# Recurrence and ternary feed-forward as one program with one fixed order per engine

### Which function is being tuned?

```python
# recurrence
xp = jnp.einsum('btd,ed->bte', x, W_in)
dt = jax.nn.softplus(jnp.einsum('btd,hd->bth', xp, W_dt) + b_dt)
a = jnp.exp(dt[..., None] * -jnp.exp(log_A))
ys[t] = a[t] * ys[t - 1] + xh[t]          # an associative scan in the reference
y = jnp.einsum('btd,ed->bte', ys, W_out)
# ternary feed-forward; each weight: s = mean(|w|), q = clip(round(w / s), -1, 1) * s
h1, h3 = x @ w1q.T, x @ w3q.T
y = (jax.nn.silu(h1) * h3) @ w2q.T
```

### What does the change do?

The two programs become one, `layer0_phase`, and no barrier stands between them. The feed-forward's tiles take fixed addresses, most of which lie on tiles of the recurrence that are dead by then, and its products use the PSUM banks of the recurrence. On each engine the work of all blocks, up to the end of the feed-forward's first group, is written out as one fixed list of steps in place of loops; later groups keep their loops. Norms of the recurrence go tile by tile, with tile loads and stores. The output product isn't copied to SBUF by ScalarE any more: statistics and norm read it in PSUM (`ysrc`). The small steps of softplus, the rest of `W_in` and the scales go from VectorE to GpSimd. Weights of the first group are loaded once the last absolute sum is done. The table with exp and ln is loaded at the start (`preload_act_table_set`).

```diff
 class BlockNorm:
+    def ysrc(self, b, t):
+        return self.y_from(TPB * b + t) if self.y_from else self.yt(b, t)
...
     def y_norm(self, act, b, tiles=range(TPB)):
         act.wait_ge(self.sem("y_shift"), TPB * b + tiles[-1] + 1)
         for t in tiles:
-            act.activation(self.yt(b, t), self.yt(b, t), ACT.Identity, bias=self.sh[:, t, :],
+            act.activation(self.yt(b, t), self.ysrc(b, t), ACT.Identity, bias=self.sh[:, t, :],
                            scale=self.r[:, t, :]).then_inc(self.sem("y_normed"), 1)
...
+def layer0_phase(nc, io, keep):
...
+        place = {"tern": 0, "sg": 4, "h_hi": 8, "h": 16, "h_lo": 20, "raw_d": 26, "wd_hi": 32, "x": 40, "wgu_hi": 72,
+                 "raw_gu": 94}
...
+        f = Swiglu(nc, ctx, s, "ffn", io["ffn_gu"], io["ffn_d"], FFN1_CHUNKS, keep, ffn_at, ps_xp, ps_dd, ps_out, ps_t,
+                   io["x_mid"], io["x_mid"])
...
+        post = BlockNorm(nc, ctx, "post", s, y, x, xT_hi, xT_lo, None, io["x"], io["x_mid"],
+                         lambda dve, n: dve.wait_ge(s("ps_out"), n + 1), lambda n: ps_out[:, n % 2, :])
...
+            sp.wait_ge(s("abs_sum"), 3 * FFN1_CHUNKS)
+            f.load_gu(sp, 0, 0)
+            f.load_gu(sp, 0, 1)
...
+            def win_lo_part(c):
+                pool.wait_ge(s("win_hi"), c + 1)
+                pool.tensor_tensor(win_lo[:, c, :], raw[:, 0, D * c:D * (c + 1)], win_hi[:, c, :].bitcast(F32),
+                                   ALU.subtract).then_inc(s("win_lo"), 1)
+
+            def softplus_sum(b):
+                pool.wait_ge(s("softplus"), b + 1)
+                pool.tensor_tensor(relu[:], relu[:], lnexp[:], ALU.add).then_inc(s("dt"), 1)
...
+            post.x_add(pool, 3, (1,), True)
+            post.y_rstd(pool, 3, (3,))
+            post.x_add(pool, 3, (2,), True)
+            post.x_rstd(pool, 3, (0,))
...
+            def first_gu(b, c):
+                if c == 0:
+                    pe.wait_ge(post.sem("xT_lo"), TPB * (b + 1))
+                if b == 0:
+                    pe.wait_ge(s("xp"), KD * NB - 1 + c)
+                    pe.wait_ge(s("mean"), 1)
+                    pe.wait_ge(s("a"), KD * NB)
+                f.gu_products(pe, 0, b, c)
+
+            def first_down(b, t):
+                if b == 0 and t < 2:
+                    pe.wait_ge(post.sem("y_normed"), NT - 1 + t)
+                f.d_products(pe, 0, b, F0, (t,))
...
+            xp_product(3, 3)
+            first_gu(0, 0)
+            post_turn(1, 3)
+            first_gu(0, 1)
+            out_product(3, 0)
+            out_product(3, 1)
+            post_turn(2, 0)
+            first_gu(1, 0)
+            out_product(3, 2)
+            post_turn(2, 1)
+            out_product(3, 3)
...
+            first_down(2, 3)
             f.pe_program(pe)
...
-        recurrence_phase(nc, io, keep)
-        ternary_phase(nc, io, keep)
+        layer0_phase(nc, io, keep)
         attention_phase(nc, io, keep)
```

More of the change, by code:

```diff
@@ L781, in sp_program, with body @@
         nm = self.norm
-        def body(g, first, last):
+        def body(g, last):
             more = not last
@@ L843, in gu_products, with d_products @@
             passes(pe, out[:, slot, :], terms).then_inc(s(done), 1)
-    def d_products(self, pe, g, b, size):
+    def d_products(self, pe, g, b, size, tiles=range(TPB)):
         s, n = self.s, NB * g + b
-        if b == 0:
-            pe.wait_ge(s("wd_split"), g + 1)
-        pe.wait_ge(s("h_lo"), self.qn(g, b, size))
-        for t in range(TPB):
+        if tiles[0] == 0:
+            if b == 0:
+                pe.wait_ge(s("wd_split"), g + 1)
+            pe.wait_ge(s("h_lo"), self.qn(g, b, size))
+        for t in tiles:
             m = TPB * n + t
@@ L913, in body @@
                             nm.hi(act, b - 3, (2, 3))
-                    elif c == 0 and not first:
+                    elif c == 0 and g > 1:
                         self.split_hi(act, g - 1, NB - 1, self.size(g - 1) - 1, CPG)
@@ L987, in body @@
                         self.split_lo(dve, g, b, c - 1)
-                        if c == 1 and b == 0 and not first:
+                        if c == 1 and b == 0:
                             self.tern_d(dve, g, size, 3 * self.start(g) + 2 * size)
@@ L1020, in pool_program, with body @@
         nm, s = self.norm, self.s
-        nm.const(pool)
-        pool.memset(self.keep["y"][:, TPB * (NB - 1):TPB * NB, :], 0.0).then_inc(s("y_zero"), 1)
-        def body(g, first, last):
+        def body(g, last):
             size = self.size(g)
@@ new lines, in _ @@
+            sp.dma_start(ident[:], io["ident"]).then_inc(s("ident"), 16)
+            for t in range(TPB):
+                sp.dma_start(y[:, t, :], io["x"][P * t:P * (t + 1), :]).then_inc(s(f"x_first{t}"), 16)
+            for c in range(KD):
+                sp.dma_start(raw[:, 0, D * c:D * (c + 1)], io["W_in"][:, D * c:D * (c + 1)]).then_inc(s(f"W_in{c}"), 16)
+            sp.dma_start(raw_dt, io["W_dt"]).then_inc(s("W_dt"), 16)
+            sp.dma_start(a[:], io["W_in_rows"]).then_inc(s("W_in_rows"), 16)
@@ new lines, in _ @@
+            sp.dma_start(sel_raw[:], io["sel"]).then_inc(s("small"), 16)
+            sp.dma_start(bdt[:], io["b_dt"]).then_inc(s("small"), 16)
+            sp.dma_start(decay[:], io["log_A"]).then_inc(s("small"), 16)
+            x_in(1)
+            sp.dma_start(raw[:, 1, :], io["W_out"]).then_inc(s("W_out"), 16)
+            abs_load(0)
+            x_in(2)
+            abs_load(1)
+            x_in(3)
+            post.tile_load(sp, 0)
+            abs_load(2)
+            post.tile_load(sp, 1)
@@ new lines, in _ @@
+            post.tile_load(sp, 2)
+            post.tile_load(sp, 3)
+            abs_load(3)
+            abs_load(4)
+            abs_load(5)
+            abs_load(6)
+            abs_load(7)
+            post.tile_store(sp, 0)
+            abs_load(8)
+            post.tile_load(sp, 4)
+            post.tile_store(sp, 1)
+            abs_load(9)
+            post.tile_load(sp, 5)
+            post.tile_store(sp, 2)
+            post.tile_store(sp, 3)
+            post.tile_load(sp, 6)
+            abs_load(10)
@@ new lines, in _ @@
+            pre.const(pool)
+            post.const(pool)
+            f.norm.const(pool)
+            pool.memset(ones[:], 1.0).then_inc(s("ones"), 1)
+            pre.x_rstd(pool, 0, (0,))
+            pre.x_rstd(pool, 0, (1,))
+            pre.x_rstd(pool, 0, (2,))
+            win_lo_part(0)
+            pre.x_rstd(pool, 0, (3,))
+            win_lo_part(1)
+            win_lo_part(2)
+            win_lo_part(3)
+            pre.x_rstd(pool, 1, (0,))
+            pre.x_rstd(pool, 1, (1,))
+            pre.x_rstd(pool, 1, (2,))
@@ new lines, in _ @@
+            pre_stats(0, 3)
+            pre.x_norm(dve, 0, (2,))
+            pre.lo(dve, 0, (0,))
+            pre.lo(dve, 0, (1,))
+            pre.x_norm(dve, 0, (3,))
+            pre.lo(dve, 0, (2,))
+            wdt_lo_part()
+            pre.lo(dve, 0, (3,))
+            select()
+            pre_stats(1, 0)
+            pre_stats(1, 1)
+            pre.x_norm(dve, 1, (0,))
+            rows_lo()
+            pre.x_norm(dve, 1, (1,))
+            pre_stats(1, 2)
+            wout_lo_part(0)
@@ new lines, in _ @@
+            pre_stats(1, 3)
+            pre.x_norm(dve, 1, (2,))
+            pre_stats(2, 0)
+            pre.x_norm(dve, 1, (3,))
+            pre.lo(dve, 1, (0,))
+            pre.x_norm(dve, 2, (0,))
+            pre_stats(2, 1)
+            pre.lo(dve, 1, (1,))
+            pre_stats(2, 2)
+            wz_lo()
+            pre.x_norm(dve, 2, (1,))
+            pre.lo(dve, 1, (2,))
+            pre.x_norm(dve, 2, (2,))
+            wout_lo_part(1)
+            pre.lo(dve, 1, (3,))
+            wout_lo_part(2)
@@ new lines, in _ @@
+            pre_stats(2, 3)
+            wout_lo_part(3)
+            pre_stats(3, 0)
+            pre.x_norm(dve, 2, (3,))
+            negate()
+            pre_stats(3, 1)
+            pre.x_norm(dve, 3, (0,))
+            pre_stats(3, 2)
+            pre.x_norm(dve, 3, (1,))
+            pre.lo(dve, 2, (0,))
+            pre_stats(3, 3)
+            pre.x_norm(dve, 3, (2,))
+            pre.x_norm(dve, 3, (3,))
+            scan(0, 0)
+            scan(0, 1)
+            split_ys(0, 0)
+            pre.lo(dve, 2, (1,))
@@ new lines, in _ @@
+            scan(0, 2)
+            split_ys(0, 1)
+            scan(0, 3)
+            split_ys(0, 2)
+            pre.lo(dve, 2, (2,))
+            split_ys(0, 3)
+            keep_state(0)
+            scan(1, 0)
+            post.y_stats(dve, 0, (0,))
+            pre.lo(dve, 2, (3,))
+            post.y_shift(dve, 0, (0,))
+            scan(1, 1)
+            post.y_stats(dve, 0, (1,))
+            post.x_stats(dve, 0, (0,))
+            post.y_shift(dve, 0, (1,))
+            scan(1, 2)
+            post.x_norm(dve, 0, (0,))
@@ new lines, in _ @@
+            post.x_stats(dve, 0, (1,))
+            post.y_stats(dve, 0, (2,))
```

(367 more changed lines are left out.)

885 lines of the change are left out of this document (420 added, 465 removed).

### What does the profiler show before the change?

One profiled execution on the slowest core, in us unless ns is written; L12 is line 12 of the kernel. 1 busy time (PEld: TensorE's weight loads), 2 busy tenths in 40 slices (PEclk: granted clock), 3 DMA queues, 4 the chain that ended last, 5 costly groups with the idle time before them and its releaser, 6 DMA issues. The chain is left out here.

```text
span 2216.4 us, 32625 instructions
## 1 busy us (share of the span) xinstructions
PE 2001.7 (90%) x10142; PEld 1675.9 (76%) x10142; DVE 1475.1 (67%) x3466; ACT 1181.1 (53%) x2944; POOL 712.3 (32%) x1013
## 2 busy tenths in 40 slices
PE   6886999965999999999999999968989999999996
PEld 4664778744888888888888888756878888888775
DVE  5556555774776767666677676885457777775665
ACT  4763122233666666666666666644356676674342
POOL 0113000144555555555555555650500000000442
PEclk9996999987999999999999999988999999999998
DMA  5143011027100000000000000122678888884553
GB/s 187 43 155 134 29 43 34 21 107 278 35 20 11 20 10 20 10 20 10 20 10 20 10 0 1 53 76 81 226 284 313 289 303 301 310 294 158 197 176 109
DMA packets 78764, 244.97 MB, mean 111 GB/s; under 512 B 9728, under 2 KB 10368, under 8 KB 76576
## 3 DMA queue, kind: packets, MB, share of 16 engines
q1 hardware_dynamic: 73488, 226.46, 29.3%
q0 software_dynamic: 5120, 16.78, 2.2%
HBM read 207.81 MB, written 45.61 MB: 114 GB/s over the span
## 5 line engine op out<-in xcount | busy, mean ns | idle before, releaser
L266 PE MATMUL att_ps_xt<-att_w_hi,xT_hi 128*128 128x512 f32 x512 | 205.5, 401 | 30.6 <-DVE att_w_lo L2024 12.6
L1967 POOL TENSOR_SCALAR att_pr<-att_pr,att_ri 128x384 f32<-128x384 f32 (+2 forms) x256 | 136.5, 546 | 275.1 <-DVE att_ri L2062 275.1
L266 PE MATMUL att_ps_xt<-att_w_hi,xT_lo 128*128 128x512 f32 x512 | 203.7, 398 | 0.0
L266 PE MATMUL att_ps_xt<-att_w_lo,xT_hi 128*128 128x512 f32 x512 | 203.4, 397 | 0.0
L2160 ACT ACTIVATE att_pr<-att_pr,att_nb,att_r 128x384 f32<-128x384 f32 (+2 forms) x256 | 168.0, 659 | 40.9 <-DVE att_nb L2049 40.2
L2105 ACT ACTIVATE att_qkv<-att_ps_xt 128x512 f32<-128x512 f32 x128 | 76.3, 596 | 196.3 <-PE att_ps_xt L266 188.5
L2152 ACT ACTIVATE att_pT_hi<-att_ps_pt 128x768 fp32r<-128x768 f32 (+2 forms) x128 | 93.7, 732 | 123.7 <-PE att_ps_e L266 122.1
L1324 POOL DMA_INDIRECT y<-moe_rows,moe_slotA x16 | 15.7, 980 | 432.8 <-DMA moe_rows<-moe_lo_f 429.6
L266 PEld LDWEIGHTS att_ps_xt<-att_w_hi,xT_hi 128*128 128x128 f32 x512 | 96.8, 189 | 61.0 <-POOL att_w_lo L1940 23.7
L1609 ACT ACTIVATE moe_rgu_hi<-y 128x1408 fp32r<-128x1408 f32 x78 | 107.6, 1383 | 56.1 <-DMA y<-in_moe_rt 40.1
L1972 POOL TENSOR_TENSOR att_rot<-att_rot 128x384 f32<-128x384 f32 x128 | 129.2, 1009 | 17.5 <-DVE att_rot L2015 17.5
(11 more groups left out here) (330 smaller groups left out, 6646.4 us busy)
## 6 DMA issues: line engine op xcount, KB each, us to landing
y<-in_moe_rt SPq DMA_DIRECT2D x78, 704.0 KB, 6.3
y<-in_moe_rt SPq DMA_DIRECT2D x39, 768.0 KB, 6.3
moe_sraw_gu<-in_moe_sgu SPq DMA_DIRECT2D x44, 512.0 KB
moe_sraw_d<-in_moe_sd SPq DMA_DIRECT2D x44, 256.0 KB
moe_xs<-in_zeros SPq DMA_DIRECT2D x39, 256.0 KB
moe_lo_f<-moe_xs SPq DMA_DIRECT2D x39, 256.0 KB, 5.5
moe_rows<-moe_lo_f SPq DMA_DIRECT2D x39, 256.0 KB, 5.0
att_raw_w<-in_qkv_w SPq DMA_DIRECT2D x8, 1024.0 KB, 4.8
```

The lines of the kernel that those rows point to most:

```text
L266: mm = pe.matmul(out, lhsT, rhs, start=(i == 0), stop=(i == len(terms) - 1))
L1967: pool.tensor_scalar(p, p, ri[:, j % 2, g:g + 1], 1.0, ALU.mult, ALU.mult).then_inc(s("p"), 1)
```

### How long did it take before?

| | |
|---|---|
| time, median of 3 runs | 2217.5 us (2215.83 to 2224.07) |
| the profiled execution's own time | 2218.23 us |
| its span in the trace | 2216.4 us |
| TensorE (PE) busy | 2001.7 us, 90% |
| VectorE (DVE) busy | 1475.1 us, 67% |
| ScalarE (ACT) busy | 1181.1 us, 53% |
| GpSimd (POOL) busy | 712.3 us, 32% |
| mean granted clock of TensorE | 0.961 |

### Did it help?

New time over old: 0.9702, so faster.

The changed kernel takes 2153.55 us (median of 4 runs, 2150.54 to 2160.53), the kernel before 2220.03 us (2215.83 to 2224.07). That is 66.5 us or 3.0% less; the ratio is 0.9702, with a 95% interval of 0.9677 to 0.9726. The spans of the two traces are 2216.4 and 2148.8 us.

A forecast was written before the change was run, and what follows sets the result against it. TensorE bounds the first 257 us, VectorE too: 198 us of work plus some 12 of start end near 210, gaining 47; less about 10 for waits, the stated gain is 38, giving 2180 us, range 2158 to 2204.

The forecast's parts named there:

- the stretch: First 257 of 2216 us, up to the feed-forward's second group: TensorE busy 198.25 us and idle for about 59.
- the seam between the two programs: 168 to 211 us, called the worst stretch: 22.84 us of products in 43 us, at a granted clock of 0.66.
- Filling the waits: First 257 us: without idle time TensorE's 198 us plus some 12 us of start end near 210, a gain of 47.
- all 35.9 us that the transposes wait: Middle of the first 257 us: the transposes wait 35.9 us in all for VectorE.
- products at full clock: TensorE in the first 257 us: a full clock would add to the gain of 47 us; no size given.
- The allowance for waits: First 257 us: about 10 us taken back for remaining or new waits, as a four-engine chain in fixed order leaves gaps.
- Time gained before it should last to the end: After the feed-forward's first group the order stays, so earlier gains should persist; no further gain given.
- VectorE as a second bound: First 257 us: VectorE busy 150.80 us, plus an estimated 7 us for adds and shifts of norms per tile.
- The way to the other side: Late tiles block engines, GpSimd's small steps become the chain, clock falls more; about 2235 us; slower by over 0.5%: 0.06.

### Why was the prediction right in direction and too small?

The main cause of the 66.5 us is that TensorE is fed almost without a break from 16 us on: over the same 787 of its instructions its idle time fell from 58.75 to 16.44 us, and with the gaps gone its granted clock rose from 0.88 to 0.98, so that its busy time fell from 195.07 to 179.00 us. The kernels in between show the two going together: with the old loops in one program TensorE was idle for 54.7 us and busy for 193.6 us; with the new fixed lists, but the feed-forward's first group left behind the recurrence, for 27.5 and 186.8 us.

- **What bounds the stretch.** The prediction read the first 257 us as 198 us of TensorE's work and 59 us of waiting, the worst of it at the seam between the two programs. That was right as an account of idle time. Filling the waits was worth 42.3 us; the prediction said 47 less 10 for waits that remain, which is 37 and not the 38 that it went on with. One reading was wrong, without harm to the sum: it put all 35.9 us that the transposes wait in the middle of the stretch, but 11.5 us of them are the first wait at the start, 13.8 us lie between 12 and 168 us, and 10.6 us at the seam.
- **The step that failed: the clock was not priced.** The prediction's sum held TensorE's 198 us constant and said only that products at full clock "would add to it", with no number. In the windows that it went by, the clock stood at 0.91 from 12 to 168 us and at 0.66 from 168 to 211 us. The same products then took 16.1 us less up to the second group, and the 32 products behind it 2.6 us less (10.42 to 7.78 us). That is 18.7 of the 28.5 us that were missed. The page "TensorE: Matmul & The Clock Gate" of the Trainium skill, section "HAM oscillation — how this bites in real kernels", counts a stretch at the lower clock as extra time of a half of its length; the traces agree in kind, with products 0.43 us apart after a drain and 0.23 us at the full clock.
- **The allowance for waits was too large.** 10 us were taken back for waits that remain or are new beyond the start. TensorE's idle time after the change is 16.44 us, of which the first 25 us hold 11.2 us, so little more than 5 us remained. This is another 5 us.
- **"Time gained before it should last to the end"** held and was too modest: the next hand-over gained as well. The first down product behind the start of the second group waited 3.17 us before and 0.55 us after. Those 2.6 us were missed too. From there to attention the changed kernel gains another 2.4 us at the same clock, whose cause stays open.
- **VectorE as a second bound.** 7 us more were expected for norms by tiles; VectorE got 11.7 us more (147.91 to 159.65 us), although 10.8 us of small steps had gone to GpSimd. It is busy 82% of the shorter stretch, and it is what TensorE still waits for: 15.5 of the remaining 16.4 us of idle time end with it. But 7.1 us of these are the first wait at the start, so behind that it held TensorE up for 8.4 us only.
- **The way to the other side did not come.** GpSimd's busy time rose from 40.74 to 73.80 us, but VectorE waited only 2.4 us in all for the inverse roots of the norms that GpSimd works out. Behind the first 16 us TensorE's longest wait is 2.94 us, so one fixed order did not keep it behind a late tile for long, and its clock rose.
- **Where it came from.** The prediction spoke mostly of the seam. With the old loops in one program without a barrier, and weights rounded early, the kernel took 2211.3 us, 9.3 us less than before; with the new lists but the first group behind the recurrence, 2176.7 us; with that group laid under the recurrence's end, 2153.6 us. So the seam gave about 32 us in its two parts, and the lists inside the recurrence 34.6 us; by other measures of the same runs each part comes out up to 4 us larger or smaller.
- **The early table load was passed over.** The change lists it, and the prediction's sum does not have it. Taken out alone, the kernel took 2163.1 us, 9.6 us more by the medians and 5.1 us more relative to the kernel before on the same chip; put alone into the kernel before, it saved about 5 us (2215.1 us). The page "ScalarE: Activation LUTs" of the Trainium skill, section "Rules for kernel authors", advises the one set that holds both exp and ln; the trace agrees: eight loads of 1283 ns are gone. By contrast the copies of the output product, nearly the same time of ScalarE (9.4 us), cost 3.1 us when they were put back, which is not clear of noise.

What stays open: some 18 us of the lists' 34.6 us were not isolated by a run, and belong to the order by tiles and the earlier start together. The traces show the start itself: TensorE's first transposes begin at 7.05 in place of 11.48 us, and in the first 25 us it is idle for 11.2 in place of 15.2 us.

### What carries over to other kernels?

When idle time of TensorE is to be filled, price two terms: the idle time, and the busy time of the products that ran at the lower clock because of it; here the second (16.1 us) was some 40% of the first (42.3 us). Time on an engine that isn't the bottleneck need not cost its own length: 9.4 us of copies on ScalarE cost about 3 us, where 10 us of table loads between softplus and the scan cost 5 to 10 us. And a barrier is worth what stands unready behind it: removing it, with weights prepared early, brought 9 to 12 us, and letting the next stage's products into the drain brought 20 to 25 us more.

### What was not expected of the hardware?

A few steps of VectorE took 1.7 to 2.7 times as long when GpSimd worked on large operands. Groups of VectorE up to 195 us, of the changed kernel and then of the kernel with the small steps back on VectorE, where GpSimd was busy 60.74 in place of 73.80 us: the first norm's scaling took 629 and 538 ns in the mean, the split of the scan's result 815 and 715 ns. In the kernel before they took 542 and 681 ns.

```profile
L884 DVE TENSOR_TENSOR rec_ys_lo<-rec_raw,rec_ys_hi 128x512 fp32r<-128x512 f32 x16 | 13.0, 815 | 0.0
...
L192 DVE TENSOR_SCALAR y<-y,pre_mv,pre_r 128x512 f32<-128x512 f32 x16 | 10.1, 629 | 1.6 <-POOL pre_r L139 1.6
```

```profile
L859 DVE TENSOR_TENSOR rec_ys_lo<-rec_raw,rec_ys_hi 128x512 fp32r<-128x512 f32 x16 | 11.4, 715 | 0.0
...
L192 DVE TENSOR_SCALAR y<-y,pre_mv,pre_r 128x512 f32<-128x512 f32 x16 | 8.6, 538 | 0.4 <-POOL pre_r L139 0.4
```

In the changed kernel 14 of the 16 scalings took 0.54 or 0.55 us and two took 1.37 and 1.13 us; 13 of the 16 splits took 0.66 to 0.69 us and three took 1.17, 1.28 and 1.79 us. Each of these five began 0.1 to 1.0 us after GpSimd had begun a step with two large operands (the rest of a split, or the addition of `x`), and ended after that step did. The longest of them, in the timelines of VectorE and GpSimd:

```profile
87.56 1.79 DVE L884 TENSOR_TENSOR rec_ys_lo<-rec_raw,rec_ys_hi 128x512 fp32r<-128x512 f32 x1
...
87.42 1.36 POOL L740 TENSOR_TENSOR rec_dt_lo<-rec_relu,rec_dt_hi 32x512 fp32r<-32x512 f32 x1 [0.44 <-ACT rec_dt_hi L1183]
```

Where VectorE's step had begun first, as a split at 57.51 us that met such a rest begun at 57.70 us, it took its usual 0.67 us. So did one that began within 0.01 us of an addition of `x` (0.69 us), and there the addition took 1.87 us. With the small steps back on VectorE, four of the five long steps were gone. So 8.1 us of steps that came back to VectorE added only about 3 us to its busy time, and moving them to GpSimd had given VectorE back less than half of their own length.
